# Stage barriers without GpSimd's drain in an eight-stage transformer kernel

**Profiler page.** One profiled execution on the slowest core, in us unless ns is written; L12 is line 12 of the kernel. 1 busy time (PEld: TensorE's weight loads), 2 busy tenths in 40 slices (PEclk: granted clock), 3 DMA queues, 4 the chain that ended last, 5 costly groups with the idle time before them and its releaser, 6 DMA issues. The chain is left out here.

```text
span 1165.5 us, 23057 instructions
## 1 busy us (share of the span) xinstructions
PE 939.4 (81%) x7896; PEld 795.2 (68%) x7897; DVE 557.6 (48%) x1506; ACT 442.0 (38%) x994; POOL 330.6 (28%) x345
## 2 busy tenths in 40 slices
PE   7999999965888978889319999977997850999980
PEld 5677777753778868788219999976886630788860
DVE  2665655653777878778300000004565610455545
ACT  3544444422777766678001111113332200333320
POOL 2210000001354445545330111111110374344440
PEclk9999999986999878989559999998998975999995
DMA  6190000025332223321448555315330132344327
GB/s 217 49 366 30 8 7 0 1 74 166 96 84 80 66 63 96 92 73 30 156 165 293 181 185 181 117 38 179 105 103 1 51 117 102 111 127 126 121 90 288
DMA packets 76569, 129.26 MB, mean 111 GB/s; under 512 B 10096, under 2 KB 55552, under 8 KB 72256
## 3 DMA queue, kind: packets, MB, share of 16 engines
q1 hardware_dynamic: 63616, 91.05, 24.7%
q0 software_dynamic: 9968, 32.64, 7.6%
q10 hardware_dynamic: 2896, 4.35, 1.1%
HBM read 83.85 MB, written 44.17 MB: 110 GB/s over the span
## 5 line engine op out<-in xcount | busy, mean ns | idle before, releaser
L1358 POOL DMA_INDIRECT ys<-r_all,to x85 | 81.4, 957 | 254.5 <-DVE r_all L1329 160.4
L1288 PE MATMUL bank<-w_all,r_all 128*128 x616 | 147.0, 380 | 0.0
L740 ACT ACTIVATE r_all<-bank,r_all 128x256 f32<-128x256 f32 x256 | 108.8, 483 | 56.2 <-DVE r_all L791 54.7
L1288 PEld LDWEIGHTS bank<-w_all,r_all 128*128 128x128 f32 x616 | 110.6, 190 | 12.1 <-issue 0.3
L1295 ACT COPY r_all<-bank 128x256 f32<-128x256 f32 x85 | 31.8, 374 | 166.6 <-PE bank L1234 161.9
L638 PE MATMUL bank<-ident,r_all 128*128 128x128 f32 x512 | 90.8, 306 | 2.3 <-issue 1.7
L1234 PE MATMUL bank<-ident,r_all 128*128 128x128 f32 x170 | 34.2, 284 | 72.0 <-DMA r_all<-zs 40.2
L791 DVE TENSOR_REDUCE r_all<-bank 128x2 f32<-128x512 f32 x128 | 86.0, 680 | 12.9 <-PE bank L628 12.7
L1254 PE MATMUL bank<-r_all,w_all 128*128 128x128 f32 x736 | 88.3, 280 | 3.6 <-DMA w_all<-in_w 3.6
L1254 PEld LDWEIGHTS bank<-r_all,w_all 128*128 128x128 f32 x736 | 86.4, 196 | 4.0 <-issue 3.9
L797 POOL TENSOR_TENSOR r_all<-r_all 128x512 f16<-128x512 f32 x64 | 75.9, 1187 | 45.4 <-ACT r_all L747 45.4
(11 more groups left out here) (192 smaller groups left out, 1818.7 us busy)
## 6 DMA issues: line engine op xcount, KB each, us to landing
w_all<-in_w SPq DMA_DIRECT2D x31, 1024.0 KB, 5.0
r_all<-zs SPq DMA_DIRECT2D x62, 144.0 KB, 2.2
w_all<-in_ew SPq DMA_DIRECT2D x12, 640.0 KB, 4.9
zs<-z_all POOLq DMA_DIRECT2D x3, 2304.0 KB, 23.0
w_all<-k_parts SPq DMA_DIRECT2D x16, 384.0 KB, 4.4
q_parts<-w_all SPq DMA_DIRECT2D x24, 128.0 KB, 2.3
k_parts<-w_all SPq DMA_DIRECT2D x8, 384.0 KB, 2.6
w_all<-q_parts SPq DMA_DIRECT2D x16, 192.0 KB, 3.4
```

Of the source, the lines that this page charges most:

```text
L740: ins = act.activation(p[:, h % 2, q, :], s_ps[h % 2][:, q * S:(q + 1) * S], ACT.Exp, bias=nmax[:, h % 2, q:q + 1])
L1288: ins = pe.matmul(y_ps[p][:, 0:D], hT[:, p, i, :], w2[:, bass.ds(e * (MK * D) + i * D, D)], start=(i == 0), stop=(i == MK - 1))
L1358: pool.indirect_dma_start(ys, bass.IndirectOffsetOnAxis(m["to"][:, j:j + 1], 0), y[:, u, :], None).then_inc(y_out[u], 16)
```

**Timings so far.**

- time, median of 3 runs: 1170.61 us (1163.03 to 1172.62)
- the profiled execution's own time: 1167.28 us
- its span: 1165.5 us
- busy: PE, DVE, ACT, POOL: 81%, 48%, 38%, 28%

**Computes.**

```python
x = x + xattn0(LN(x), ctx)         # 8 heads of 64, out projection and bias
# layer 0, feed-forward block
x = x + msa(LN(x), w_qkv, w_proj)  # 16 heads of 16
x = x + moe0(LN(x))                # 8 experts, the best one per token, hidden 1024, gelu
# layer 1
x = x + xattn1(LN(x), ctx)         # one head of 256
z = LN(x)
x = x + shared(z) + moe1(z)        # 15 experts, best 3 per token, hidden 256, relu
```

**Modification.** All six `with nc.Block()` statements get `no_gpsimd_drain=True`; two of them, the router's and the experts', serve two stages each, which makes eight stages. In the three attention stages GpSimd also gets one wait for its own last instructions. The router, the experts and the join get nothing more: in the first two GpSimd already ends with such waits, and in the join it has no work.

```diff
@@ cross0
-    with nc.Block() as block:
+    with nc.Block(no_gpsimd_drain=True) as block:
...
             pool.wait_ge(start, 6)
             turns(pool, pool_turn)
+            pool.wait_ge(bo_added, B)
@@ self0
-    with nc.Block() as block:
+    with nc.Block(no_gpsimd_drain=True) as block:
...
             ln_power(pool, ln[0], 0)
             turns(pool, pool_turn)
+            pool.wait_ge(t_pool, 2 * B)
@@ cross1
-    with nc.Block() as block:
+    with nc.Block(no_gpsimd_drain=True) as block:
...
             pool.memset(v[:, :, D:D + 1], 1.0).then_inc(ones_set, 1)
             turns(pool, pool_turn)
+            pool.wait_ge(z_kept, B)
```

**Outcome.** Change in run time: -1.1%.

| | before | after |
|---|---|---|
| time, median | 1170.75 us (1163.03 to 1172.62, 4 runs) | 1157.68 us (1155.56 to 1159.58, 4 runs) |
| ratio, 95% interval | | 0.9891 [0.9862, 0.992] |
| span of the profiled execution | 1165.5 us | 1157.8 us |

The kernel is 1.1% or 13.1 us faster; by the interval of the ratio it is between 9 and 16 us. The two profiled executions lie only 7.7 us apart, because the one of before is a quick one (1167.28 us) and the one of after the slowest of its four (1159.58 us); so the comparison has to be made stage by stage.

The account below looks back on a forecast made before the run. The last engine at each stage's barrier was taken to count, GpSimd's drain at four scatter-stage ends: gaps of 14.3 us less four 0.28 us barriers give 13.2 us off 1170.61, so 1157 us, range 1152 to 1166.

Parts of the forecast that it names:

- the bare barrier: At each of the four scatter-stage ends: a barrier without drain costs about 0.28 us, subtracted from each idle gap.
- the price of a drain deferred to the end: At one drain at the program's end: clearing up deferred there gives back all 13 us or a little more.
- the barriers of the other four stages: At attention and join ends: added waits are on long complete semaphores and cost nothing; no change was counted there.
- The barrier at attention stages: At self- and cross-attention ends: the drain is hidden; the next transfer follows VectorE's last add by 0.28 us.
- Reading the idle gaps: At routing and expert ends: idle gaps of 1.83, 2.49, 4.35 and 5.63 us sum to 14.3; 13.2 us go.
- The drain as a walk through finished scatters: At routing and expert ends: the gap grows with 16, 23, 48 and 62 scatters, by close to 0.08 us each.
- Why the drain gave nothing: At routing and expert ends: GpSimd already waits for its scatters' landing, so the drain only stands alone on the path.
- The rival, that the work is only deferred: At later scatters or one final drain: deferred clearing returns all 13 us or more, time 1171 us; no separate chance.
- The other form of it, that the next stages' scatters pay: In later scatter stages: deferred clearing falls on their scatters, giving back all 13 us or a little more; no separate chance.
- No second gain or loss, as the stages behind start from the same cold clock: In stages behind the shortened ends: they start from the same cold clock, hence no second gain.

**Why the prediction was right, and which terms were off.**

The prediction of 1157 us (range 1152 to 1166) met the measured 1157.68 us, and for the reason that it gave. That the two agree within 1 us is in part luck: the prediction took off 13.2 us, the traces account for some 12, and the measured gain of 13.1 us is itself known only to about 3 us. Two terms were mis-sized, the bare barrier and the price of a drain deferred to the end; and the barriers of the other four stages, each about 0.1 us slower after, were put at nothing.

**Main cause.** At the ends of the two routing and the two expert stages of the kernel before, GpSimd first waited for its scatters to land and then executed a drain of 1.37, 1.93, 3.98 and 5.11 us, with every engine and the DMA idle. The change removes these 12.4 us. Shown: with the drain left out in these four stages alone the kernel took 1159.26 us against 1170.15; with it left out in the other four alone, 1172.54 us. That is 2 us slower than before, of which some 0.9 us can be accounted for (0.5 us in a drain that then had more to clear, the rest slower barriers); the remainder is open.

**The barrier at attention stages.** The prediction said that the drain there is hidden and that nothing is to be had. Right: the drain of cross-attention 0 ran 55 us ahead of the stage's end. It did not foresee that these ends would lose about 0.1 us each.

**Reading the idle gaps.** From last landing to next transfer it read 1.83, 2.49, 4.35 and 5.63 us, took off 0.28 us each for a bare barrier, and got 13.2 us. Measured from the last scatter's start to the next transfer, the gaps shrank by 12.5 us: 0.43, 0.54, 0.34 and 0.50 us are left instead of 0.28. The term was 0.7 us too large. The barrier without the drain is itself about 0.1 us slower (0.37 instead of 0.28 us behind VectorE's last add at the end of cross-attention 0), which would make 0.4 of the 0.7; the landing is only known as a median, and the rest lies within that.

**The drain as a walk through finished scatters, about 0.08 us each.** Right as a price, up to 110 scatters: (5.105 - 1.367) / (62 - 16) = 0.081 us per scatter. The same price fits the two kernels that kept some of the drains. Where only the scatter stages kept them, the drain behind 16 scatters also had the six zero-fills to clear, transfers with which GpSimd writes zeros to DRAM in cross-attention 0, and took 1.87 us. Where only the attention stages and the join kept them, the drain of cross-attention 1 was 3.2 us longer for 39 scatters, and that of the join took 9.05 us for 110. Bytes did not enter at these sizes: the zero-fills move 924 to 2304 KB each, a scatter 128 rows of about 1 KB, and the six zero-fills made the drain 0.50 us longer, 0.084 us each. By the Trainium skill, page "DMA: Bandwidth & Descriptors", section "SWDGE vs HWDGE vs iDMA", transfers issued from GpSimd have their descriptors computed by software and appended to rings. That fits a cost of GpSimd alone; that the drain handles those rings is an inference, no trace here shows it.

**Why the drain gave nothing.** The prediction said that GpSimd's own waits already cover the landing. By the same page, section "Two DMAs through the same engine are not ordered", the completion semaphore's full increment is what says that the data has landed. This case agrees in time: the drain of routing 1 began at 980.8 us, about 2.6 us after its last scatter started, where the median landing took 2.5, and the 4 us behind it moved no byte (GB/s 0).

**The rival, that the work is only deferred.** The work is deferred indeed, and the prediction was right to fear it: with one drain put back, at the end of the last expert stage, it took 9.30 us and the kernel 1168.54 us. But the kernel after executes no drain of GpSimd behind its first transfer, so this bill is not presented. And with one drain put back in the join, where GpSimd has nothing to do, it again took 9.30 us and the kernel 1158.05. The rival's price of all 13 us in one final drain was too high. The other form of it, that the next stages' scatters pay, came true in small: in the kernel after, three scatters are issued 0.31, 0.43 and 0.47 us later than the others behind the VectorE instruction that they wait for. The scatter behind each is on time again, so no loss of time is seen from them.

**No second gain or loss, as the stages behind start from the same cold clock.** No second gain is seen: 13.1 us measured against about 12 in the traces is within the interval. The premise held at routing 0, routing 1 and experts 1, where the idle end still ran at a granted clock of 0.50. It failed at experts 0: there the shorter gap ended while the clock was still 1.00. Nothing came of it, because it fell to 0.50 within the first 0.5 us of cross-attention 1. That stage took 112.0 us at a clock of 0.93 in the trace of before and 114.9 us at 0.90 in that of after; with its own drain kept and the four exposed ones left out it took 115.3 us at 0.90, and with the four kept and its own left out 115.9 us at 0.90. So no part of the change alone brings this difference, and its cause is open.

**What to carry to other kernels.**

Look in the trace for GpSimd's drain at each barrier, and for stretches behind a last scatter in which every engine and the DMA are idle: where GpSimd has already waited for its transfers, that time can go. The drain's price grew with the number of transfers that GpSimd had issued since its last drain, 0.08 us each up to 110 of them, not with their bytes. If a drain is needed, put it where GpSimd is idle and others work: the same 9.30 us cost 10.5 us at the end of experts 1 and nothing measurable in the join, where the drain started 23 us ahead of the stage's end. Dropping drains in some stages makes the next one longer, so one that was hidden may surface: with the drains of the four scatter stages left out, that of cross-attention 1 grew from 0.86 to 4.05 us and ended level with VectorE's.

**What the hardware showed that was not expected.**

A single drain behind all 155 software transfers (6 + 16 + 23 + 48 + 62) took 9.30 us in both kernels that had one, as much as some 114 transfers at 0.081 us, though the drain behind 110 transfers in another kernel took the full 9.05 us. Either some 41 of the 155 had been cleared up on the way, or one drain's work has an upper end; which of the two is not shown.

Something is done on the way. Timeline of before, at scatter 22 of the 23 in experts 0 (start us, duration us, engine, line, operation):

```profile
774.90 0.42 DVE L1329 COPY r_all<-bank 128x256 f32<-128x256 f32 x1 [3.03 <-PE bank L1288]
775.60 0.96 POOL L1358 DMA_INDIRECT ys<-r_all,to  x1 [2.50 <-DVE r_all L1329]
```

The same scatter in the kernel after:

```profile
775.37 0.42 DVE L1331 COPY r_all<-bank 128x256 f32<-128x256 f32 x1 [3.03 <-PE bank L1290]
776.38 0.97 POOL L1360 DMA_INDIRECT ys<-r_all,to  x1 [2.81 <-DVE r_all L1331]
```

From the end of VectorE's copy to the scatter it is 0.28 us before and 0.59 after. All scatters of the two expert stages but the very last follow VectorE by 0.27 to 0.29 us in before, and in the two kernels that kept the drains either behind the scatters or everywhere else. In the kernel after, and in both kernels with one drain at or behind the end of experts 1, three do not, the same three each time: this one (0.59 us), and scatters 27 and 43 of experts 1 (0.71 and 0.75 us), the 44th, 120th and 136th software transfer since the start. The 1.2 us that they lose would be some 15 transfers at the drain's price, not 41. It is not the number of transfers alone that sets them off: in the kernel that had cleared the six zero-fills early and then let 110 scatters pile up, none was late. In the routing stages the scatters follow each other every 1.26 us with and without the drains. What sets off the late ones, and whether they cost time in a kernel whose GpSimd is busier, was not tried.
